# Low parts of the attention values from TensorE and ScalarE in the first block's prelude, with three smaller moves

**Profile.** One profiled execution on the slowest core, in us unless ns is written; L12 is line 12 of the kernel. 1 busy time (PEld: TensorE's weight loads), 2 busy tenths in 40 slices (PEclk: granted clock), 3 DMA queues, 4 the chain that ended last, 5 costly groups with the idle time before them and its releaser, 6 DMA issues. The chain is left out here.

```text
span 1630.0 us, 45931 instructions
## 1 busy us (share of the span) xinstructions
PE 1459.7 (90%) x18473; PEld 856.6 (53%) x18473; DVE 1059.5 (65%) x1274; ACT 915.4 (56%) x1563; POOL 1307.5 (80%) x1285
## 2 busy tenths in 40 slices
PE   5786998999989999999999999999999999299792
PEld 2332774555545555555555555555555555154582
DVE  8668446776687766666666666666766620786454
ACT  3532444656646656666666666666666565266551
POOL 6664447999779999999999999999999999267064
PEclk9556999999999999999999999999999999599996
DMA  4233111100001101100101001101000000222212
GB/s 159 64 93 92 45 48 53 47 18 20 20 19 25 24 18 25 23 20 22 25 21 25 22 20 25 24 18 26 22 18 19 4 2 2 96 91 75 66 46 99
DMA packets 61905, 64.36 MB, mean 39 GB/s; under 512 B 11889, under 2 KB 54265, under 8 KB 61442
## 3 DMA queue, kind: packets, MB, share of 16 engines
q1 hardware_dynamic: 57090, 51.92, 12.1%
q0 software_dynamic: 4608, 9.51, 1.7%
HBM read 22.37 MB, written 15.88 MB: 23 GB/s over the span
## 5 line engine op out<-in xcount | busy, mean ns | idle before, releaser
L1273 POOL TENSOR_TENSOR prob_space<-prob_space 128x512 f16<-128x512 f32 x1024 | 1058.3, 1068 | 72.1 <-ACT prob_space L1177 58.7
L1177 ACT ACTIVATE prob_space<-ps 128x512 f32<-128x512 f32 x1024 | 605.5, 598 | 424.1 <-PE ps L875 422.9
L1316 DVE TENSOR_REDUCE top<-ps 128x1 f32<-128x2048 f32 x242 | 553.9, 2289 | 198.0 <-PE ps L921 197.8
L814 PEld LDWEIGHTS ps<-values,prob_space 128*128 128x128 bf16 x4096 | 385.2, 98 | 216.8 <-POOL prob_space L1273 74.6
L814 PE MATMUL ps<-values,prob_space 128*128 128x65 f16 x4096 | 487.9, 194 | 2.5 <-POOL prob_space L1273 1.8
L816 PE MATMUL ps<-values,prob_space 128*128 128x64 f16 x4096 | 485.1, 195 | 0.0
L817 PE MATMUL ps<-values,prob_space 128*128 128x65 f16 x4096 | 482.5, 193 | 0.0
L816 PEld LDWEIGHTS ps<-values,prob_space 128*128 128x128 bf16 x4096 | 386.4, 98 | 92.3 <-issue 12.5
L875 PE MATMUL ps<-set 65*128 65x512 f16 x1024 | 392.4, 383 | 0.0
L874 PE MATMUL ps<-set 128*128 128x512 f16 x1024 | 389.9, 381 | 1.0 <-ACT prob_space L1177 0.7
L817 PEld LDWEIGHTS ps<-values,prob_space 128*128 128x128 f16 x4096 | 385.6, 99 | 0.0
(11 more groups left out here) (390 smaller groups left out, 2019.2 us busy)
## 6 DMA issues: line engine op xcount, KB each, us to landing
set<-set SPq DMA_DIRECT2D x320, 64.0 KB, 2.0
contexts<-in_f_w SPq DMA_DIRECT2D x8, 512.0 KB, 3.7
yT<-in_f_w SPq DMA_DIRECT2D x12, 288.0 KB, 2.7
sorted<-values SPq DMA_DIRECT2D x1, 2600.0 KB, 9.4
sorted<-d_empty SPq DMA_DIRECT2D x1, 2600.0 KB, 8.6
prob_space<-sorted SPq DMA_DIRECT2D x1, 2080.0 KB, 10.8
f_rows<-sorted SPq DMA_DIRECT2D x1, 2080.0 KB, 12.0
yT<-chosen SPq DMA_DIRECT2D x8, 256.0 KB, 3.3
```

What stands on the lines that cost most here:

```text
L814: pe.matmul(o, buf(prob_high, j), v[:, 0:OW], start=(mt == 0 and j == 0), stop=False, skip_group_check=True)
L1177: act.activation(blk(prob, u % PBUF), unit_bank(u), ACT.Exp).then_inc(exp_done, 1)
L1273: pool.tensor_tensor(blk(prob_low, u % PBUF), blk(prob, u % PBUF), blk(prob_high, u % PBUF), ALU.subtract).then_inc(low_done, 1)
L1316: dve.reduce_max(top[:, at:at + 1], ps[:, M_BANK:M_BANK + NB, :].rearrange("p b w -> p (b w)"), AX_X).then_inc(max_taken, 1)
```

**Timings so far.**

| what | value |
|---|---|
| median of 3 runs | 1631.32 us (1624.25 to 1634.29) |
| the profiled execution's own time | 1631.76 us |
| its span | 1630.0 us |
| TensorE busy | 1459.7 us (90%) |
| GpSimd busy | 1307.5 us (80%) |
| VectorE busy | 1059.5 us (65%) |
| ScalarE busy | 915.4 us (56%) |

**Reference program.**

```python
xn = layernorm(x)                                  # 2048 x 128
# s: 16 heads of 64, values V enter every head
V  = (xn @ Wv.T + bv).reshape(N, H, HD)
w  = softmax(SCALE * adaptive_scale * (Q @ K.T))
s  = layernorm(xn + (w @ V) @ Wo.T + bo) * gamma + beta
# g: src = xn
x1 = layernorm(xn + (xn @ in_v.T + b_v) @ out_w.T + out_b) * ln1_g + ln1_b
probs = softmax(x1 @ gate_w.T + gate_b); top 2 of 8, renormalised -> combine
g  = layernorm(x1 + sum_e combine[e] * (relu(x1 @ w1[e].T + b1[e]) @ w2[e].T + b2[e]))
x  = x + s * silu(g)
```

**Modification.** A unit's low part no longer comes from a subtraction on GpSimd or VectorE: after ScalarE has copied the high part, TensorE adds the product of minus the identity and that high part into the same PSUM bank, and ScalarE copies what is left, the low part. The values have three PSUM banks in place of two. Units 4 to 7 now stand behind the sorting products, and units 8 to 31 between the halves of the maxima; none stand among the transposes of `x1`. The bias of the value path is written into PSUM by eight products ahead of the transposes, in place of four GpSimd additions to the tokens. GpSimd's preparation of `b1` moves behind its key and weight splits, and ScalarE's wait for the DRAM clearing moves behind the first norm. The maxima and their halves are kept in fp16 and turned in fp16. The later gate steps stand 32 attention units apart in place of 8.

```diff
-V_BANKS = (6, 7)
-V_RING = 3
-V_EARLY = 18
+V_BANKS = (6, 7, 0)
+V_FIRST, V_NEXT = 4, 8
...
-GATE_AT = {divmod(12 + 8 * _n, STEPS): _what for _n, _what in enumerate(GATE_STEPS)}
-ROOT_AT = divmod(12 + 8 * GATE_STEPS.index(("variance", 0)) + 2, STEPS)
+GATES_IN_Y = GATE_STEPS.index(("start y", 0)) + 1
+GATE_AT = {divmod(12 + 8 * _n, STEPS): _what for _n, _what in enumerate(GATE_STEPS[:GATES_IN_Y])}
+GATE_AT.update({divmod(12 + 32 * _n, STEPS): _what for _n, _what in enumerate(GATE_STEPS[GATES_IN_Y:], 3)})
+ROOT_AT = divmod(12 + 32 * (GATE_STEPS.index(("variance", 0)) - GATES_IN_Y + 3) + 4, STEPS)
...
-        top, halves = sb("top", 2 * NT), sb("top_halves", 2 * EARLY)
...
-        all_ones = sb("all_ones", P, F16, 2)
+        all_ones, minus16 = sb("all_ones", P, F16, 2), sb("minus_ident", P, F16)
...
-        f0_wv, f0_wo, wvo, bias_row = (ctxT[:, i * D:(i + 1) * D] for i in range(4))
+        f0_wv, f0_wo, wvo, bias_parts = (ctxT[:, i * D:(i + 1) * D] for i in range(4))
+        bias_row, bias_high, bias_low = f0_wv, blk2(bias_parts, 0), blk2(bias_parts, 1)
...
                 if kind == "N":
                     pe.wait_ge(max_taken, taken(i * NT + (n + 1) * NT // 2))
                     at = (i % 2) * NT + n * NT // 2
-                    pe.transpose(out[0:NT // 2, 0:P], top[:, at:at + NT // 2], ident[:, :]).then_inc(job_ready, 1)
+                    pe.transpose(out.bitcast(F16)[0:NT // 2, 0:P], top[:, at:at + NT // 2], K.ident16[:, :]).then_inc(job_ready, 1)
...
+                    if u == V_BANKS.index(0):
+                        pe.wait_ge(xnT_ready, HIGH + 1)
+                    if u == V_FIRST:
+                        pe.wait_ge(sorter.sem, Router.LOGITS)
                     if half == 0 and t % TPB == 0:
-                        pe.wait_ge(x0_ready, LOW + t // TPB + 1)
-                    out = bank(V_BANKS[u % 2])
-                    ge(pe, v_high, min(u - 1, V_EARLY))
-                    ge(pe, v_late, u - 1 - V_EARLY)
+                        pe.wait_ge(low_ready, t // TPB + 1)
+                    out = bank(V_BANKS[u % len(V_BANKS)])
+                    ge(pe, v_low, u - len(V_BANKS) + 1)
                     x_high, x_low = xn_high[:, t * P:(t + 1) * P], xn_low[:, t * P:(t + 1) * P]
                     pe.matmul(out, x_high, blk(wv_part[0], half), start=True, stop=False)
                     pe.matmul(out, x_high, blk(wv_part[1], half), start=False, stop=False)
                     pe.matmul(out, x_low, blk(wv_part[0], half), start=False, stop=False)
                     pe.matmul(out, all_ones[:, :], blk(v_bias, half), start=False, stop=True).then_inc(v_mm, 1)
+                    if u > 0:
+                        rest_of_values(u - 1)
...
+            def rest_of_values(u):
+
+                if u == 0:
+                    pe.wait_ge(minus_set, 2)
+                pe.wait_ge(v_high, u + 1)
+                pe.matmul(by_head(bank(V_BANKS[u % len(V_BANKS)])), minus16[:, :], value(u, 0), start=False, stop=True,
+                          skip_group_check=True).then_inc(v_rest, 1)
 
...
                 if i == 0:
                     pe.wait_ge(k_doubled, NB * 16)
+                    pe.wait_ge(added, BASE_ADDED + NB)
                 if i == 1:
...
             pe.wait_ge(K.ident_ready, 2)
+            pe.wait_ge(added, BIAS_SPLIT + 1)
+            pe.wait_ge(moved, WVO_MOVED + 1)
+            pe.wait_ge(minus_set, 1)
+            for b in range(NB):
+                out = tokens(bank(4 + b))
+                pe.matmul(out, all_ones[0:1, :], spread(bias_high[0:1, :], TPB, 1), start=True, stop=False, skip_group_check=True)
+                pe.matmul(out, all_ones[0:1, :], spread(bias_low[0:1, :], TPB, 1), start=False, stop=False, skip_group_check=True)
             for t in range(NT):
                 pe.wait_ge(xn_ready, t + 1)
                 pe.transpose(ps[:, t // TPB, (t % TPB) * P:(t % TPB + 1) * P], yT[:, t * D:(t + 1) * D],
                              ident[:, :]).then_inc(xn_turned, 1)
...
             for t in range(NT):
                 pe.wait_ge(xnT_ready, t // TPB + 1)
                 pe.matmul(ps[:, 4 + t // TPB, (t % TPB) * P:(t % TPB + 1) * P], xnT[:, t * P:(t + 1) * P], wvo,
-                          start=True, stop=True).then_inc(multiplied, 1)
+                          start=False, stop=True, skip_group_check=True).then_inc(multiplied, 1)
             for n in range(NB):
                 projection(0, n)
-            units_of_values(0, 4)
+            units_of_values(0, V_FIRST)
...
                 for t in range(TPB):
                     pe.transpose(turn_bank(b)[:, t * P:(t + 1) * P], x1[:, (b * TPB + t) * P:(b * TPB + t + 1) * P],
                                  ident[:, :]).then_inc(multiplied, 1)
-                if b < NB - 1:
-                    units_of_values(4 + 2 * b, 6 + 2 * b)
                 if b > 0:
                     gates(b - 1)
             gates(NB - 1).then_inc(multiplied, 1)
-            units_of_values(10, 14)
             places.tensor_totals(pe, totals_out, sorter)
             places.tensor_ranks(pe, ranks_out, counts_out, sorter)
-            units_of_values(14, V_EARLY)
...
             pe.wait_ge(sorter.sem, Sorter.STEPS)
             for b in range(NB):
                 if b > 1:
...
                 for t in range(b * TPB, (b + 1) * TPB):
                     pe.transpose(turn_bank(b)[0:E0, (t % TPB) * P:(t % TPB + 1) * P], sorter.w[:, t * E0:(t + 1) * E0],
                                  ident[:, :]).then_inc(multiplied, 1)
-            units_of_values(V_EARLY, V_EARLY + 2)
...
             for b in range(NB):
                 pe.wait_ge(moved, CT_MOVED + b + 1)
                 ge(pe, added, BASE_ADDED + b - 1 if b > 1 else 0)
                 for t in range(b * TPB, (b + 1) * TPB):
-                    pe.matmul(ps[:, b % 2, (t % TPB) * P:(t % TPB + 1) * P], cT[:, t * P:(t + 1) * P], b2,
+                    pe.matmul(ps[:, 4 + b % 2, (t % TPB) * P:(t % TPB + 1) * P], cT[:, t * P:(t + 1) * P], b2,
                               start=True, stop=True).then_inc(multiplied, 1)
 
...
             for i in range(2 * EARLY):
                 half_of_maximum(i)
-                if V_EARLY + 2 + i < VALUE_UNITS:
-                    units_of_values(V_EARLY + 2 + i, V_EARLY + 3 + i)
-            pe.wait_ge(added, BASE_ADDED + NB)
+                if V_NEXT + i < VALUE_UNITS:
+                    units_of_values(V_NEXT + i, V_NEXT + i + 1)
+                    if V_NEXT + i + 1 == VALUE_UNITS:
+                        rest_of_values(VALUE_UNITS - 1)
+            pe.wait_ge(v_low, VALUE_UNITS)
             job(("N", 0, 0))
...
                     act.wait_ge(v_mm, u + 1)
-                    if u < V_EARLY:
-                        ge(act, v_low, u - V_RING + 1)
-                        act.activation(blk(v32, u % V_RING), src, ACT.Copy)
-                    act.activation(value(u, 0), by_head(src), ACT.Copy).then_inc(v_high, 1)
+                    act.activation(value(u, 0), by_head(bank(V_BANKS[u % len(V_BANKS)])), ACT.Copy).then_inc(v_high, 1)
+                    if u > 0:
+                        rest_of_values(u - 1)
+
+            def rest_of_values(u):
+                act.wait_ge(v_rest, u + 1)
+                act.activation(value(u, HD + 1), by_head(bank(V_BANKS[u % len(V_BANKS)])), ACT.Copy).then_inc(v_low, 1)
 
...
-            act.wait_ge(empty_step, EMPTY_SET + 16)
             act.activation(wv_part[0], wv, ACT.Copy).then_inc(v_part, 1)
...
-            act.wait_ge(b1_step, B1_SET)
...
-            units_of_values(0, 4)
+            act.wait_ge(empty_step, EMPTY_SET + 16)
+            units_of_values(0, V_FIRST)
...
                 act.activation(blk(x1T, b), turn_bank(b), ACT.Copy).then_inc(moved, 1)
-                if b < NB - 1:
-                    units_of_values(4 + 2 * b, 6 + 2 * b)
             act.activation(record_high[0], tokens(x1), ACT.Copy).then_inc(x_split, 1)
...
-            units_of_values(10, V_EARLY)
...
             expert_weights(5)
+            units_of_values(V_FIRST, V_NEXT)
...
-            units_of_values(V_EARLY, V_EARLY + 4)
+            units_of_values(V_NEXT, V_NEXT + 6)
             expert_weights(6)
+            units_of_values(V_NEXT + 6, V_NEXT + 10)
             expert_weights(7)
-            units_of_values(V_EARLY + 4, VALUE_UNITS)
+            units_of_values(V_NEXT + 10, VALUE_UNITS)
+            rest_of_values(VALUE_UNITS - 1)
...
-            def units_of_values(a, b):
-                for u in range(a, b):
-                    pool.wait_ge(v_high, u + 1)
-                    pool.tensor_tensor(value(u, HD + 1), by_head(blk(v32, u % V_RING)), value(u, 0),
-                                       ALU.subtract).then_inc(v_low, 1)
...
-            pool.memset(all_ones[:, :], 1.0).then_inc(v_bias_split, 1)
+            pool.memset(all_ones[:, :], 1.0).then_inc(minus_set, 1)
+            pool.wait_ge(minus_set, 1)
```

(111 more changed lines are left out.)

**Predicted.** The prediction took the prelude's chain through VectorE to bound the gain: 5, 10, 3 and 4 us less make 22, with no net change in the maxima, so 1631.3 - 22 = 1609 us, between 1598 and 1627.

**Effect.** The kernel needs nearly the same time, 0.37% more.

The kernel after takes 1637.59 us (median of 7 runs, 1636.2 to 1641.23) where the kernel before takes 1631.32 us: a ratio of 1.0037, with a 95% interval of 1.002 to 1.0054. It is slower by some 6 us, where 22 us less was forecast. The span of its profiled execution is 1635.3 us; TensorE is busy for 1478.7 us, VectorE 1030.2, GpSimd 1280.2 and ScalarE 923.6.

A forecast was written before the change was run, and what follows sets the result against it.

The forecast's parts named there:

- The gain ahead of the maxima: Prelude before the maxima: four shrinking pieces of VectorE's chain make them begin 22 us earlier than 111.97 us.
- 5 us net: Prelude, input norm and bias: 7.4 us less for the norm, eight bias products costing up to 0.5 us each.
- The shorter input norm: Prelude, VectorE: sixteen applications of 740 ns each become 0.28 us each without GpSimd beside them, 7.4 us less.
- VectorE's wait for the logits: Prelude: 14.93 us idle becomes about 5 us without six value units among the transposes, 10 less.
- The sorting steps: Prelude: they meet less GpSimd work, 3 us less, an estimate.
- from their end to the maxima: Prelude, before the maxima: eight value units fewer ahead of the transposed weights, about 4 us less.
- The step that failed: Maxima, 44.7 us before: TensorE, fuller, runs at the higher clock for most of them, no net change.
- The strongest slower case: Maxima: low clock holds, products not overlapped, 81 us in place of 45, kernel about 1645 us; slower by over 1% 0.09.
- The attention: Attention: halved transposing work and spread gate steps give 1 us at most.

**Why the prediction was wrong.**

The kernel after was forecast at 1609 us and took 1637.59 us against 1631.32 us before. The main cause is TensorE's clock during the row maxima of head 0, the last part of the prelude. There TensorE sat at its lower level (granted clock 0.50, 1.2 GHz) for 72 us on end, and an iteration of one half of a maximum and one unit of values took 3.01 us. With 16 products of no use issued back to back just ahead, and nothing else changed but a wait ahead of them for a free bank, the clock rose to 1.00 and stayed there, the same iteration took 1.72 us, and the kernel took 1610.59 us, against 1628.96 us for the kernel before measured beside it (ratio 0.987, 0.9831 to 0.991).

**The gain ahead of the maxima came, in sum.** It was put at 22 us and was 21.6 us (first half reduced at 90.38 us in place of 111.97). The terms were off. `x1` was complete 13.1 us earlier, where only 5 us net were counted. The shorter input norm gave 6.4 us of it (4.18 us in place of 10.64; 7.4 were counted, from a mean of 740 ns, but those rows overlap). Other VectorE work ahead of `x1` shrank too, which was not counted: the low part of the key and query weights from 5.44 to 0.29 us, the first four applications of the norm that makes `x1` from 3.58 to 1.11. VectorE's wait for the logits, without the value units among the transposes, shrank by 2.7 us, not 10: it was 12.25 us after, and one reason stands in the trace: ScalarE, which copies the turned `x1`, first had an expert weight to round whose load kept it waiting until 49.2 us, 2 us after `x1` was complete, and its copies come behind that. ScalarE's timeline in the kernel after:

```profile
49.17 1.06 ACT L1122 ACTIVATE f_w<-contexts 128x1024 f16<-128x1024 f32 x1 [7.30 <-DMA contexts<-in_f_w]
50.13 1.06 ACT L1158 ACTIVATE yT<-ps 128x512 f32<-128x512 f32 x2
```

The sorting steps took 15.9 us in place of 20.5 (3 us less were forecast), and from their end to the maxima 15.2 us passed in place of 16.4 (4 us less were forecast).

**The step that failed** is the sentence that TensorE, being fuller, would run at the higher clock for most of the maxima, with no net change there. The maxima took 77.6 us in place of 44.7, 32.9 us more, and that ate the gain. With the clock up, by the burst, they took 46.8 us (95.3 to 142.1), close to the forecast; so the work was priced rightly and the clock was not. The records' busy time of 71.96 in 72 us looks like a full engine and isn't one: at each change between products of 2, 64 and 128 rows the next product started 0.11 to 0.13 us late, four times in 3.01 us. With the bias product made over 128 rows, two of these gaps went; the clock was up by the third iteration, an iteration took 1.51 us, and the kernel took 1603.74 us against 1628.96 us before (ratio 0.9828, 0.9805 to 0.9851). That the gaps hold the clock down, and not the number of rows at work, is argued and not shown: that run changes both. Nor do such gaps always hold it down: without the identity product an iteration had three of them in 2.47 us, in the kernel before and in the one with the low parts back on VectorE, and there the clock rose. So that the low clock cost the time is shown; what kept it low stays open.

The Trainium skill, "TensorE: Matmul & The Clock Gate", Part 1, says that the throttled state is the default and that activity releases it. The burst agrees (0.50 before it, 1.00 after it); no run shows what kept it at 0.50 through 72 us that records cover almost wholly. The Trainium skill, "Trainium Kernel Development and Optimization", section Performance Expectations, says that matmul busy time is a bad metric for the distance to the roofline, because matmuls are pipelined; the 71.96 us here agree.

**The strongest slower case named the mechanism.** It had the low clock hold through the maxima at 3.2 us an iteration, 81 us in all, and a kernel of 1645 us. Measured were 3.01 us, 77.6 us and 1637.59 us.

**The new product's own price** is smaller than the clock's. With the low parts of units 8 to 31 made by VectorE again, an iteration took about 2.47 us at the low clock, 0.54 us less, and the clock was up for part of the maxima; the kernel took 1616.03 us.

**The attention** was put at 1 us less and was 7.5 us shorter in the profiles. The spread gate steps alone, in the kernel before, gave 3.6 us (ratio 0.9978, 0.9963 to 0.9993). The length goes with TensorE's clock, which was at 0.50 for 23.9 us of the attention before and for 10.2 us after. That the kernel after got the short one is luck as far as the runs show: four kernels with the same attention program, spread steps included, took 1122.8 to 1130.6 us for it, with 10.2 to 27.3 us at 0.50. What makes the clock fall there was not tested.

**What to carry to other kernels.**

Before work is moved to an engine that "will be fuller and so faster", price it at that engine's lower clock, and see what the engine did before its clock rose in the trace at hand. Where products of few rows alternate with products of many, read start-to-start distances and not busy time. A product padded to full rows with zeros may cost nothing and gain much: here the kernel with the padded bias took 1603.74 us where the kernel after took 1637.59. Work taken off the path ahead of a serial stretch pays only if the stretch that receives it has room at the speed it will really have.

**What the runs showed of the hardware.**

Not expected: TensorE's clock, which had been at 1.00 from 82 to 84 us and fell near 85 us during the products on 8 rows ahead of the maxima, then stayed at 0.50 for 72 us under products that followed each other without any wait for another engine, and again in the kernel that differed only in its gate steps. In kernels without the identity product it rose some 8 us (before) and 15 us (low parts by VectorE) after the maxima began, at 2.47 us an iteration. Once up it held at iterations of 1.51 and 1.72 us, in which TensorE waited for no other engine, to the end of the values. With the low parts by VectorE it fell near 118 us, after TensorE had waited for VectorE's maxima five times between 107 and 117 us, 3.6 us in all. In the attention, the length of seven profiles went with the time at 0.50: 1122.8 us with 10.2 us of it, 1130.0 and 1130.6 us with 27.3. A product of 2 or 64 rows beside one of 128 delayed the start by 0.11 to 0.13 us at the low clock.
